# Context and sums in one pass for two of a unit's four attention steps, with block transposes on VectorE

**Profiler page.** How to read it: one execution, slowest core, us unless ns; L and a number is a source line. 1 busy time by engine, 2 the same in 40 slices (tenths; PEclk the granted TensorE clock), 3 DMA queues, 4 the chain that set the end, 5 groups by cost and what they waited for, 6 DMA issues and landing times.

```text
span 879.9 us, 25398 instructions; the slowest of 8 cores (874.4 to 879.9 us)
## 1 busy us (share of the span) xinstructions
PE 826.9 (94%) x10060; PEld 593.4 (67%) x10060; DVE 573.7 (65%) x1641; ACT 517.1 (59%) x956; POOL 301.6 (34%) x371
## 2 busy tenths in 40 slices
PE   7988896999999999999999999999999999999995
PEld 3436675888887545888885547888854578887542
DVE  3337554598675568787873677957646778666466
ACT  2432544767765466777745566776555676765542
POOL 0003402465460134555530144555112445542011
PEclk9999999999999999999999999999999999999998
DMA  6893504234340022334320023343100434341000
GB/s 153 186 283 128 140 16 133 66 103 113 94 123 3 0 69 80 104 105 116 97 74 1 18 80 91 101 130 98 51 1 17 112 82 108 107 113 28 0 1 12
DMA packets 71472, 73.38 MB, mean 83 GB/s; under 512 B 8970, under 2 KB 68330, under 8 KB 71098
## 3 DMA queue, kind: packets, MB, share of 16 engines
q1 hardware_dynamic: 68366, 69.75, 29.3%
q10 hardware_dynamic: 2124, 1.72, 0.8%
q0 software_dynamic: 864, 0.29, 0.2%
HBM read 16.45 MB, written 0.99 MB: 20 GB/s over the span
## 4 chain that ended last, share of the span: by engine, by line
PE 64%; DVE 16%; issue 10%; POOL 4%; ACT 3%; DMA 2%; ACTq 0%; DVEq 0%; POOLq 0%
PE psum L858 12%; PE psum L915 11%; PE psum L572 8%; PE psum L475 6%; PE psum L600 5%; PE psum L517 4%; DVE neg_max L1279 4%; PE psum L552 4%; PE psum L534 4%; PE psum L581 3%; DVE st L1255 3%; POOL rstd L1645 2%; DVE z_tok L1269 2%; PE psum L595 2%; PE psum L587 2%
## 5 line engine op out<-in xcount | busy, mean ns | idle before, releaser
L957 ACT ACTIVATE probs<-psum 121x484 f32<-121x484 f32 x288 | 150.3, 574 | 137.8 <-PE psum L572 119.1
L1279 DVE TENSOR_REDUCE neg_max<-psum 121x8 bf16<-121x968 f32 x144 | 167.2, 1161 | 45.0 <-PE psum L517 37.3
L1645 POOL TENSOR_TENSOR rstd<-veps,minus_half 121x4 f32<-121x4 f32 x64 | 64.6, 1010 | 250.8 <-DVE veps L1264 250.5
L1184 ACT ACTIVATE h1T<-psum,ecols 128x484 f32<-128x484 f32 x128 | 84.2, 664 | 86.8 <-PE psum L858 82.1
L915 PE MATMUL psum<-h1T,w 128*128 128x484 f32 x256 | 123.6, 569 | 0.0
L858 PE MATMUL psum<-x1T,w 128*128 128x484 f32 x256 | 123.6, 571 | 0.0
L534 PE MATMUL psum<-q_stack,k_stack 96*128 96x121 bf16 (+1 forms) x1152 | 110.4, 218 | 0.0
L552 PE MATMUL psum<-ident_b,neg_max 121*128 121x121 bf16 x1104 | 105.6, 218 | 0.5 <-DVE neg_max L1279 0.3
L517 PE MATMUL psum<-k_stack,q_stack 96*128 96x121 bf16 (+1 forms) x1152 | 87.1, 218 | 16.0 <-DVE neg_max L1279 14.8
L517 PEld LDWEIGHTS psum<-k_stack,q_stack 96*128 96x128 bf16 (+1 forms) x1152 | 69.6, 98 | 45.6 <-issue 25.3
L572 PE MATMUL psum<-probs,v_one 121*32 121x121 f32 x2304 | 87.9, 269 | 0.0
(11 more groups left out here) (176 smaller groups left out, 1372.8 us busy)
## 6 DMA issues: line engine op xcount, KB each, us to landing
q_stack<-q_part SPq DMA_DIRECT2D x216, 121.0 KB, 2.3
k_stack<-k_part SPq DMA_DIRECT2D x204, 121.0 KB, 2.4
x1T<-in_x SPq DMA_DIRECT2D x15, 468.8 KB, 5.8
w<-in_w SPq DMA_DIRECT2D x2, 2048.0 KB, 16.9
k_stack<-k_part ACTq DMA_DIRECT2D x12, 121.0 KB, 3.2
out<-acc SPq DMA_DIRECT2D x3, 242.0 KB
wo<-in_wo SPq DMA_DIRECT2D x1, 512.0 KB, 8.7
bo_rows<-in_bo_rows SPq DMA_DIRECT2D x1, 512.0 KB, 11.2
```

Of the source, the lines that this page charges most:

```text
L957: act.activation(probs[b % 2][0:T, half * C:(half + 1) * C], psum[0:T, 2 + half, 0:C], ACT.Exp, scale=MLA_SCALE if unit == 0 else EXP_SCAL ...
L1184: act.activation(h1T[:, c * C:(c + 1) * C], bank(c), ACT.Gelu, bias=ecol(f"bf1_{c}", e)).then_inc(gelu1_done.sem, 1)
L1279: dve.tensor_reduce(neg_max[b % 2][0:T, :].rearrange("p (a h) -> p a h", a=2), psum[0:T, 0:2, 0:C].rearrange("p a (h k) -> p a h k", h=HG) ...
L1645: pool.tensor_tensor(dst[0:T, 0:m], src[0:T, 0:m], minus_half[0:T, 0:m], ALU.pow).then_inc(rstd_sig.sem, 1)
```

**Old kernel.**

| what | value |
|---|---|
| median of 3 runs (lowest to highest) | 881.77 us (880.84 to 884.6) |
| profiled execution: its time, span of the slowest core | 881.74 us, 879.9 us |
| spans of the eight cores | 874.4 to 879.9 us |
| busy: TensorE, VectorE, ScalarE, GpSimd | 826.9, 573.7, 517.1, 301.6 us |
| chain that ended last: TensorE, VectorE, issue, GpSimd, ScalarE | 64, 16, 10, 4, 3% |
| line 572 (`weigh`) in that chain | 8% |

**Reference program.**

```
attn = jax.nn.softmax(jnp.einsum('bhqd,bhkd->bhqk', q * scale, k), axis=-1)
ctx = jnp.einsum('bhqk,bhkd->bhqd', attn, v).transpose(0, 2, 1, 3).reshape(b, s, d)
ctx = ctx @ Wo.T + bo
x = _layernorm(x + ctx, g1, be1)
```

**Change tried.** In steps 0 and 1 of a unit `weigh` makes one pass: every head has its own columns of bank 7, and the padding of the values, now 1.0 instead of 0.0, gives the sums in the rows beside the context. At step 3 VectorE turns the bank in blocks of 32 by 32 into `turned` (which shares its memory with s_tok) and takes the reciprocals of 32 columns; GpSimd multiplies into `shares`; at step 0 of the next unit VectorE turns the product back into the context tile. Steps 2 and 3 keep the two passes, ScalarE's reciprocal and VectorE's product. Step 2 waits for the turning of the bank. GpSimd's issue of the rotary key transfers for the next MLA layer moves to behind the new product.

```diff
@@ -61,6 +61,7 @@
 
 HP = 32
 HG = 4
+PAIR_W = 256
 UNITS = E + 1
 STEPS = UNITS * G
 EARLY = 2
@@ -121,6 +122,7 @@
 
 
         log_sums, recip = sb("log_sums", 2 * T), sb("recip", 2 * T)
+        shares, inv_sums = sb("shares", PAIR_W), sb("inv_sums", 2 * PAIR_W // HP)
 
         const = {name: recip if name == "causal" else sb(name, n) for name, n in CONSTS}
         c_ = const
@@ -172,9 +174,10 @@
 
         own_relu = [sb(f"own_relu{i}", C) for i in range(NQ)]
         other_relu = [h1T[:, i * C:(i + 1) * C] for i in range(SETS)]
-        expert_ctx = [h1T[:, 0:C], h1T[:, C:2 * C]]
-        mla_ctx = sb("mla_ctx", C)
-        w_tok = s_tok
+        ctx_cols = PAIR_W + 2 * T
+        expert_ctx = [h1T[:, 0:ctx_cols], h1T[:, ctx_cols:2 * ctx_cols]]
+        mla_ctx = sb("mla_ctx", ctx_cols)
+        w_tok = turned = s_tok
         g_gt, g_ge = yT[0][:, 0:G * E * E], y2[:, 0:G * E * E]
         cqT, ckvT, h_bn = y2, yT[0], yT[1]
         keysT, gT = y2, x0T
@@ -240,7 +243,9 @@
 
 
         a_done, max_done, b_done, exp_done, av_done = signals("a_done max_done b_done exp_done av_done", STEPS)
-        log_done, rec_done, norm_done = signals("log_done rec_done norm_done", STEPS // 2)
+        norm_done = Signal("norm_done", STEPS // 2)
+        turned_done, inv_done, shares_done, log_done, rec_done = signals(
+            "turned_done inv_done shares_done log_done rec_done", UNITS)
 
 
         b_half, exp_half = signals("b_half exp_half", STEPS)
@@ -559,9 +564,22 @@
                 if b == 0:
                     pe.wait_ge(v_out.sem, v_out.to(through(q, unit)))
                 pe.wait_ge(exp_done.sem, exp_done.to(step + 1))
-                if b % 2 == 0:
+                if b == 0:
                     pe.wait_ge(norm_done.sem, norm_done.to(step // 2))
+                if b == 2:
+                    pe.wait_ge(turned_done.sem, turned_done.to(through(q, unit)))
                 pe.nop(nofuse=True)
+                if b < 2:
+                    for g in range(2):
+                        for j in range(H // 2):
+                            h = 2 * j + g
+                            at = (b * H + h) * HP
+                            col_at = g * PAIR_W + b % 2 * T
+                            m = pe.matmul(psum[HP * j:HP * (j + 1), 7, col_at:col_at + T], v_one[par][0:T, at:at + HP],
+                                          probs[b % 2][0:T, h * T:(h + 1) * T], start=True, stop=True,
+                                          skip_group_check=True)
+                    m.then_inc(av_done.sem, 1)
+                    return
                 for part in range(2):
                     for g in range(2):
                         for j in range(H // 2):
@@ -578,7 +596,8 @@
 
                 pe.wait_ge(norm_done.sem, norm_done.to(through(q, unit) * G // 2))
                 for b in range(G):
-                    m = pe.matmul(bank_tok(i, b), seq(src, b), wslice(w, e), start=True, stop=True)
+                    at = b // 2 * PAIR_W + b % 2 * T
+                    m = pe.matmul(bank_tok(i, b), src[:, at:at + T], wslice(w, e), start=True, stop=True)
                 m.then_inc(wo_done.sem, 1)
 
             def to_feature(src, i, signal, parts=D, base=0, width=D):
@@ -959,14 +978,13 @@
 
             def reciprocals(q, unit, b, step):
 
-                if b % 2 == 0:
+                if b < G - 1:
                     return
-                pair = step // 2
                 act.wait_ge(av_done.sem, av_done.to(step + 1))
-                act.wait_ge(rec_done.sem, rec_done.to(pair))
+                act.wait_ge(rec_done.sem, rec_done.to(place(q, unit)))
                 act.activation(log_sums[:, :], psum[:, 7, 2 * T:4 * T], ACT.Ln).then_inc(log_done.sem, 1)
-                act.wait_ge(log_done.sem, log_done.to(pair + 1))
-                act.wait_ge(norm_done.sem, norm_done.to(pair))
+                act.wait_ge(log_done.sem, log_done.to(through(q, unit)))
+                act.wait_ge(norm_done.sem, norm_done.to(step // 2 - 1))
                 act.activation(recip[:, :], log_sums[:, :], ACT.Exp, scale=-1.0).then_inc(rec_done.sem, 1)
 
             def top(q, unit, side, i):
@@ -1217,7 +1235,9 @@
 
 
             for t_ in v_one:
-                dve.memset(t_[:, :], 0.0)
+                dve.memset(t_[:, 0:2 * H * HP], 1.0)
+                dve.memset(t_[:, 2 * H * HP:], 0.0)
+            dve.memset(psum[:, 7, :], 1.0)
             for i in range(3):
                 dve.memset(ones[:, i * DH:(i + 1) * DH], float(i == 1))
             for t_ in (*q_stack, *k_stack):
@@ -1286,17 +1306,42 @@
                                       causal_b[0:T, 0:T].rearrange("p (o k) -> p o k", o=1).to_broadcast([T, H, T]),
                                       ALU.add).then_inc(masked_done.sem, 1)
 
-            def norm_ctx(q, unit, b, step):
-
-                if b % 2 == 0:
-                    return
-                dst = mla_ctx if unit == 0 else expert_ctx[(unit - 1) % 2]
-                dve.wait_ge(rec_done.sem, rec_done.to(step // 2 + 1))
+            def ctx_of(q, unit, b):
+
                 if unit >= 3:
                     dve.wait_ge(wo_done.sem, wo_done.to(through(q, unit - 2)))
                 if (q, unit, b) == (1, 0, 1):
                     dve.wait_ge(wo_done.sem, wo_done.to(through(0, 0)))
-                dve.tensor_tensor(dst[:, (b - 1) * T:(b + 1) * T], psum[:, 7, 0:2 * T], recip[:, :],
+                return mla_ctx if unit == 0 else expert_ctx[(unit - 1) % 2]
+
+            def turn_sums(q, unit, b, step):
+
+
+                at = place(q, unit)
+                dve.wait_ge(av_done.sem, av_done.to(step + 1))
+                if unit == 1:
+                    dve.wait_ge(acc_done.sem, acc_done.at(q, 0))
+                elif unit or q >= EARLY:
+                    reader = (q, unit - 1) if unit else (q - EARLY, E)
+                    dve.wait_ge(zs_done.sem, zs_done.at(*reader))
+                dve.transpose(turned[:, :], psum[:, 7, :]).then_inc(turned_done.sem, 1)
+                dve.wait_ge(turned_done.sem, turned_done.to(at + 1))
+                dve.reciprocal(inv_sums[:, :],
+                               turned.rearrange("p (c x) -> p c x", x=HP)[:, :, DH]).then_inc(inv_done.sem, 1)
+
+            def turn_back(q, unit, b, step):
+
+
+                dve.wait_ge(shares_done.sem, shares_done.to(place(q, unit) + 1))
+                dst = ctx_of(q, unit, b)
+                at = b // 2 * PAIR_W
+                dve.transpose(dst[:, at:at + PAIR_W], shares[:, :]).then_inc(norm_done.sem, 1)
+
+            def norm_ctx(q, unit, b, step):
+
+                dve.wait_ge(rec_done.sem, rec_done.to(through(q, unit)))
+                dst = ctx_of(q, unit, b)
+                dve.tensor_tensor(dst[:, PAIR_W:PAIR_W + 2 * T], psum[:, 7, 0:2 * T], recip[:, :],
                                   ALU.mult).then_inc(norm_done.sem, 1)
 
             def a_hbn(n):
@@ -1423,7 +1468,11 @@
                         row_max(*steps[i + 1])
                     if i == 6:
                         a_norm2_out(0)
-                    if i and i % 2 == 0:
+                    if i in (2, 6):
+                        turn_sums(*steps[i - 1])
+                    if i in (3, 7):
+                        turn_back(*steps[i - 2])
+                    if i == 4:
                         norm_ctx(*steps[i - 1])
                     if i == 5:
                         a_norm2(0, 6)
@@ -1546,10 +1595,12 @@
                     if 0 < i < len(steps) - 1:
                         row_max(*steps[i + 1])
                     if i and b == 0:
+                        turn_back(*steps[i - 3])
                         norm_ctx(*steps[i - 1])
+                    more(unit - 1 if unit else E, b)
                     if b == 3:
-                        norm_ctx(*steps[i - 2])
-                    more(unit - 1 if unit else E, b)
+                        turn_sums(*steps[i - 2])
+                turn_back(*steps[-3])
                 norm_ctx(*steps[-1])
                 if not ahead:
                     residual(E - 1)
@@ -1645,6 +1696,18 @@
                 pool.tensor_tensor(dst[0:T, 0:m], src[0:T, 0:m], minus_half[0:T, 0:m],
                                    ALU.pow).then_inc(rstd_sig.sem, 1)
 
+            def share(q, unit, b, step):
+
+
+                at = place(q, unit)
+                pool.wait_ge(inv_done.sem, inv_done.to(at + 1))
+                pool.wait_ge(norm_done.sem, norm_done.to(step // 2))
+                pool.tensor_tensor(
+                    shares.rearrange("p (c g x) -> p c g x", g=2, x=DH),
+                    turned.rearrange("p (g c x) -> p c g x", g=2, x=HP)[:, :, :, 0:DH],
+                    inv_sums.rearrange("p (g c o) -> p c g o", g=2, o=1).to_broadcast([128, PAIR_W // HP, 2, DH]),
+                    ALU.mult).then_inc(shares_done.sem, 1)
+
             def ahead_power(n, k):
 
                 at = G if k == 2 else 0
@@ -1684,7 +1747,9 @@
                 low(pool, 1, 0, 0)
                 r_lows(1)
```

(10 more changed lines are left out.)

**Estimate beforehand.** VectorE's chain and TensorE's work were taken to bound alternating stretches of a unit. 881.8 us plus 14 of waiting less 5 saved gave about 890 us; the forecast was 889.5 us, range 879 to 898.

**Effect.** Run time went up by 1.5%.

The changed kernel takes 897.18 us (median of 4 runs, 894.03 to 999.12) against 882.73 us before; the ratio is 1.0152 with a 95% interval of 1.0106 to 1.0197, so it is slower by 13.4 us (0.0152 of 882.73). The run of 999.12 us was one in which a die ran at a low clock, and the ratio leaves it out. The profiled execution took 895.58 us; its cores span 887.7 to 893.8 us, where they spanned 874.4 to 879.9 us.

A forecast was written before the change was run, and what follows sets the result against it.

The forecast's parts named there:

- the saved weighing lies beside VectorE's chain: Weighing of steps 0 and 1 halves, 32 us in 36 units, but inside VectorE's stretch; only 5 us in all arrives.
- the prediction's expert 0: Units with no residual beside the weighing of steps 0 and 1; claimed to save 0.8 us, against 0.1 us for most units.
- step 2 waits for the turned bank: Weighing of step 2 waits until VectorE, after its other step 3 work, has turned bank 7; some 14 us together.
- its twelve units: Units said to wait for the turn: gate's ranking 1.9 us, latent norms 0.7, rotation 1.2, first norm 1.5.
- the sum: Whole kernel: 881.8 us plus 14 us of added waiting less 5 us of saved weighing, given as about 890 us.
- GpSimd's product and the turn back have room: The product on GpSimd and VectorE's turn back were said to have room; no time was added for them.
- The way to the other side: VectorE's turn mostly early in the twelve units, or TensorE binding more: half of 32 us arrives, about 868 us; faster by over 0.5%: 0.13.

**Why the prediction was right in direction and short in size.**

**Main cause.** The change is slower because TensorE's weighing of steps 2 and 3 waits for VectorE to turn bank 7, behind VectorE's other work of step 3: 16.5 us of waiting in 16 units on core 1, and 6.1 us more because TensorE, after standing for 1.96 us, did the next weighing largely at half the granted clock in four of them. Against these 22.6 us stand 9.5 us that the smaller weighing can save on that core, measured by leaving one pass out of the kernel before; other units come out 1.7 us shorter than these two terms give, and the balance is 11.4 us on core 1 (702.60 less 691.19). Of the 1.7 us, 1.3 us lie in the four units behind the long waits, where VectorE's last instruction for the gate's shares no longer meets a subtraction of GpSimd's (0.19 us instead of 1.09). By the runs of all cores the change costs 13.4 us; on cores 0, 2 and 4 one more wait, of 1.72 us, was followed by a slow weighing (3.22 to 3.39 us). With the turn put ahead of the other work the long waits and the half clock behind them are gone and the time is that of the kernel before (ratio 0.9994).

**That the saved weighing lies beside VectorE's chain.** The prediction said that of about 32 us of TensorE's work only 5 would arrive, since the weighing of steps 0 and 1 runs while VectorE goes from residual over norm to row maximum. Right in kind: with one of its two passes simply left out, the kernel before became 10.3 us faster (ratio 0.9883, 0.9854 to 0.9912), and the usual units kept their 13.78 us. The size was off by half. The units of expert 1 (the prediction's expert 0) gave 0.5 to 1.8 us each against 0.8 predicted; those of expert 6 in the first two turns gave 0.83 us, where 0.1 was said for most units, and those of expert 7 in the last two turns 0.7 and 1.5 us.

**That step 2 waits for the turned bank.** Right, and near in each kind: with the gate's ranking 1.9 us predicted, 1.96 measured; with the first latent norm 1.5 and 1.72; with the other latent norms 0.7 and 0.57; with the rotation 1.2 and 1.02. The turn itself was taken as 0.7 us and took 0.71 us. Four more waits, of 0.23 us at the end of each turn's attentions, were not counted. The sum was put at some 14 us, against 16.5 measured; the prediction's own prices add up to 15.8 us over its twelve units (four of 1.9, two of 1.5, four of 0.7, two of 1.2), so most of this gap is a slip in the adding.

**What the sum left out.** The step that failed is the one that priced a wait at its length. In the units with the gate's ranking a wait of 1.96 us cost 3.5 us (17.3 us a unit against 13.8), since the weighing behind it took 3.3 instead of 1.8 us. Unread products put into that wait on TensorE left the wait's end where it was and brought the weighing back to 1.80 us and the clock to 1.00. So on core 1 the cost was 22.6 us where 14 were put in, 2.5 us of the difference by the waits and 6.1 us by the clock.

**How the errors add up.** The forecast was 7.7 us more than the kernel before (889.5 less 881.8), though its own sum, 881.8 + 14 - 5, gives 890.8; measured were 13.4 us more. On core 1 the cost was put 8.6 us too low and what stands against it some 6 us too low (9.5 and 1.7 us against 5), so the two errors largely cancel. That the forecast came this near is in part luck.

**That GpSimd's product and the turn back have room.** The prediction put no time for them. Right for TensorE, which hardly waited longer for the context than before (2.5 us for that of the MLA layers on core 1, 2.3 before). VectorE did wait for the product, 10.5 us in 18 units on core 1. With the turn put first it showed: in one unit VectorE came 0.67 us later out of that wait, met GpSimd's subtractions, and the unit grew by 1.8 us over the kernel before. Two such units and the four of the third expert, 1.1 us each, make 8.1 of the 10.2 us by which the kernel with the turn first stays behind the one with the pass simply left out (core 1).

**The way to the other side.** The prediction's strongest case for a faster kernel was that half of the 32 us might come through if VectorE turned the bank in time. It did not, and the half was not there: the pass left out brought 10.3 us at no cost. With the turn first and, in step 0, VectorE's other work ahead of the turn back, the kernel took 877.0 us, 0.64% less than before (0.38 to 0.90%).

**What to carry to other kernels.**

A saving on the busiest engine is worth what the stretch it lies in is bound by: leave the work out of the old kernel, result or not, and the ceiling is known in one run. When an operation is moved to another engine, look where in that engine's order it lands and who stands behind it; here the new 0.7 us of VectorE work made TensorE wait for nothing in the usual units and for 2 us where the gate's ranking was queued ahead of it. Price a wait of TensorE of about 2 us with what the clock does after it: here 3.5 us.

**What the runs showed of the hardware.**

- TensorE's granted clock fell to half after it had stood for 1.96 us, with two waits of 0.40 and 0.44 us shortly ahead, in all four cases on core 1, and the weighing of 1.80 us that followed took 3.3 to 3.4 us. On all eight cores it took 3.0 to 3.4 us in 28 of 32 cases and 1.80 us in the other four; with unread products in that wait it took 1.80 us in all 32. After the wait of 1.72 us in the first turn the weighing was slow on cores 0, 2 and 4 (3.22 to 3.39 us) and took 1.80 us on the other five. After waits of 1.02 and 0.57 us the weighings stayed at 1.80 us on core 1. The length of the last wait alone does not tell it: with the turn first in the ranking units only, one weighing on core 1 took 3.25 us, at half clock, behind waits of 0.28, 0.42, 0.35 and 0.23 us, and in the changed kernel the same waits on that core were followed by 1.80 us.
- VectorE's small instructions stood while GpSimd subtracted: a scaling of 128 columns took 1.21 us instead of 0.34 us, and a product of 32 columns 0.97 us instead of 0.19 us, each beside a subtraction of 1.10 us on GpSimd. The Trainium skill, page "SBUF — State Buffer", section "Who interferes with whom", says that VectorE and GpSimd share a pair of ports; when VectorE runs in a two-port mode, the one that issues first holds the pair for the whole instruction and the other stands, and a VectorE instruction with two SBUF inputs contends with a GpSimd instruction that reads SBUF. The trace agrees in that the product of 32 columns ended 0.05 us after the subtraction beside it; in which mode the scaling ran no run here shows.
- VectorE's turning in blocks took 0.71 us for 512 columns out of PSUM and 0.45 us for 256 columns out of SBUF; the reciprocal of the sums (16 columns with a stride of 32, not 32 columns) took 0.25 us, and GpSimd's product over 256 columns 0.65 us.
